# Slab 0's first two tiles taken side by side, and the first layer of slab 1 at later steps

**Trace summary.** How to read it: one execution, slowest core, us unless ns; L and a number is a source line. 1 busy time by engine, 2 the same in 40 slices (tenths; PEclk the granted TensorE clock), 3 DMA queues, 4 the chain that set the end, 5 groups by cost and what they waited for, 6 DMA issues and landing times.

```text
span 238.7 us, 3885 instructions; the slowest of 8 cores (236.1 to 238.7 us)
## 1 busy us (share of the span) xinstructions
PE 231.4 (97%) x1016; PEld 179.5 (75%) x1016; DVE 185.0 (78%) x593; ACT 176.2 (74%) x611; POOL 164.5 (69%) x176
## 2 busy tenths in 40 slices
PE   7997999999999999999999999999999999999996
PEld 7974776777776777876788778877787778888885
DVE  2777986799499867999596986979696729698971
ACT  2358983896697768995799669986899579988622
POOL 4546578488795987899878775586729672968740
PEclk9999999999999999999999999999999999999999
DMA  3494089489893699558755697454406533455200
GB/s 94 101 209 117 16 175 223 103 164 251 196 233 80 130 258 294 98 111 195 210 93 103 143 224 196 77 99 89 87 13 121 99 67 61 88 97 112 56 3 0
DMA packets 13672, 30.36 MB, mean 127 GB/s; under 512 B 2273, under 2 KB 4354, under 8 KB 13650
## 3 DMA queue, kind: packets, MB, share of 16 engines
q0 software_dynamic: 5344, 16.26, 37.1%
q1 hardware_dynamic: 8306, 13.86, 20.2%
HBM read 13.59 MB, written 0.79 MB: 60 GB/s over the span
## 4 chain that ended last, share of the span: by engine, by line
PE 81%; DVE 7%; DMA 5%; ACT 3%; issue 2%; POOL 1%; SPq 0%; DVEq 0%
PE mix L993 23%; PE mix L995 22%; PE mix L994 22%; PE layer_ps L972 9%; DVE prod L808 4%; DMA prod<-in_w 3%; PE layer_ps L964 2%; ACT prod L628 2%; DVE pairs L757 2%; DMA land<-in_table,idx 1%; POOL land L505 1%; PE layer_ps L946 1%; DMA ids_sb<-in_ids_t 1%; PE mix L1084 1%; PE mix L1037 1%
## 5 line engine op out<-in xcount | busy, mean ns | idle before, releaser
L628 ACT ACTIVATE prod<-mix,x 128x128 f32<-128x128 f32 x420 | 116.4, 387 | 29.6 <-PE mix L995 28.4
L808 DVE SCALAR_TENSOR_TENSOR prod<-mix,x,prod 128x128 f32<-128x128 f32 x348 | 95.1, 341 | 28.4 <-ACT prod L628 19.3
L993 PE MATMUL mix<-w_hi,cur_hi 128*128 128x512 f32 x256 | 113.8, 444 | 2.6 <-DVE w_lo L709 2.1
L995 PE MATMUL mix<-w_hi,cur_lo 128*128 128x512 f32 x256 | 100.2, 391 | 0.0
L994 PE MATMUL mix<-w_lo,cur_hi 128*128 128x512 f32 x256 | 100.2, 391 | 0.0
L993 PEld LDWEIGHTS mix<-w_hi,cur_hi 128*128 128x128 f32 x256 | 48.1, 188 | 21.3 <-issue 5.8
L994 PEld LDWEIGHTS mix<-w_lo,cur_hi 128*128 128x128 f32 x256 | 48.2, 188 | 15.4 <-issue 7.0
L995 PEld LDWEIGHTS mix<-w_hi,cur_lo 128*128 128x128 f32 x256 | 48.0, 188 | 10.5
L546 POOL DMA_DIRECT2D prod<-prod x30 | 28.0, 932 | 33.6 <-DVE prod L808 25.7
L555 POOL TENSOR_TENSOR part<-prod 128x512 f32<-128x512 f32 x30 | 47.6, 1586 | 5.0 <-DMA prod<-prod 5.0
L628 ACT ACTIVATE prod<-mix,x_twice 128x128 f32<-128x128 f32 x144 | 40.1, 397 | 11.0 <-PE mix L995 10.8
(11 more groups left out here) (84 smaller groups left out, 128.8 us busy)
## 6 DMA issues: line engine op xcount, KB each, us to landing
prod<-prod POOLq DMA_DIRECT2D x30, 512.0 KB, 5.1
window<-fields_scratch SPq DMA_DIRECT2D x24, 256.0 KB, 5.8
prod<-in_w SPq DMA_DIRECT2D x4, 512.0 KB, 5.9
base<-fields_scratch SPq DMA_DIRECT2D x6, 256.0 KB, 4.1
top<-in_top SPq DMA_DIRECT2D x2, 512.0 KB, 8.8
fields_scratch<-land SPq DMA_DIRECT2D x12, 64.0 KB
base_last<-fields_scratch SPq DMA_DIRECT2D x9, 64.0 KB, 3.4
window_last<-fields_scratch SPq DMA_DIRECT2D x9, 64.0 KB, 2.4
```

What stands on the lines that cost most here:

```text
L628: op = nc.scalar.activation(prod[:, tile % PROD_TILES, i, cols], mix[(n * STEPS + s) % MIX_BANKS][:, cols], ACT.Copy, scale=scale_of(n, j, h))
L808: nc.vector.scalar_tensor_tensor(so_far, mix[(n * STEPS + s) % MIX_BANKS][:, cols], scale_of(n, j, h), so_far, ALU.mult, ALU.add).then_inc ...
L993: nc.tensor.matmul(bank[:], hi, w1_hi[:, cols], start=True, stop=False)
L995: nc.tensor.matmul(bank[:], lo, w1_hi[:, cols], start=False, stop=True).then_inc(mix_done, 1)
```

**Starting point.**

| what | value |
|---|---|
| time, median of 3 runs | 241.42 us (241.27 to 242.05) |
| the profiled execution's own time | 240.64 us |
| its span, slowest core (all cores) | 238.7 us (236.1 to 238.7) |
| granted clock of TensorE, every core | 1.0 |
| busy: TensorE, VectorE, ScalarE, GpSimd | 231.4, 185.0, 176.2, 164.5 us |
| share of TensorE in the chain that ended last | 81% |

**Computes.**

```python
x0 = prev = e                                   # (rows, 32 fields, 32 dims)
for W in (filter_0, filter_1):                  # 32*32 x 128, then 32*128 x 128
    z = einsum('bhd,bmd->bhmd', x0, prev)
    cur = relu(einsum('bpd,pn->bnd', z.reshape(b, h * m, d), W[0]))
    prev = cur
    outs.append(cur)
z = sum(concatenate(outs, axis=1), axis=-1)     # 256 numbers a row
h = maximum(concatenate([z, dense_ctx]) @ W_top1 + b_top1, 0)
y = maximum(h @ W_top2 + b_top2, 0) @ W_top3
```

**Modification.** Slab 0's steps now take tiles 0 and 1 in turn for each slice of `w1` (`ORDER`); the counts that engines wait for follow that order. Steps 0 and 1 are issued before half 1's first layer, and the banks are numbered from 4. Rounding and subtracting of `w1` are spread over the first steps, and half 1's low part follows step 5. Slab 1's column products, transposes and copies, its first layer, finish and low part move to later steps, as do the pair products of slab 2. Tile 1's roles hold five A in place of four. The parts left out of the diff put `prods_with`, `all_prods`, `macs_with`, `all_macs` and `bank_of` in the place of the earlier counts and bank numbers.

```diff
@@ -50,7 +50,7 @@
 MIX_BANKS = 6
 
 ROLES = ["ADADADAD", "ADADAADA"] * 2
-FIRST_ROLES = ["ADADAADA", "ADADADAD", "ADADADAD", "ADADAADA"]
+FIRST_ROLES = ["ADADAADA", "AADADADA", "ADADADAD", "ADADAADA"]
 LAST_ROLES = ["ADADADAD", "ADADADAD", "ADADADDD", "ADADADAD"]
 PROD_TILES = 4
 MAX_A = max(r.count("A") for r in FIRST_ROLES + ROLES + LAST_ROLES)
@@ -76,14 +76,35 @@
     return [k for k, r in enumerate(roles(tile)) if r == "D"]
 
 
-def prods_before(tile):
-
-    return sum(len(a_steps(i)) for i in range(tile))
-
-
-def macs_before(tile):
-
-    return sum(len(d_steps(i)) for i in range(tile)) * GROUP
+def taken_in_order():
+
+    side_by_side = [(tile, k) for k in range(TILE_STEPS) for tile in range(TILES // 2)]
+    return side_by_side + [(tile, k) for tile in range(TILES // 2, ALL_TILES) for k in range(TILE_STEPS)]
+
+
+ORDER = taken_in_order()
+SCALAR_ORDER = [(tile, k) for tile, k in ORDER if roles(tile)[k] == "A"]
+VECTOR_ORDER = [(tile, k) for tile, k in ORDER if roles(tile)[k] == "D"]
+
+
+def prods_with(tile, i):
+
+    return SCALAR_ORDER.index((tile, a_steps(tile)[i])) + 1
+
+
+def macs_with(tile, i):
+
+    return (VECTOR_ORDER.index((tile, d_steps(tile)[i])) + 1) * GROUP
+
+
+def all_prods(tile):
+
+    return prods_with(tile, -1)
+
+
+def all_macs(tile):
+
+    return macs_with(tile, -1)
 
 
 def additions(tile):
@@ -106,15 +127,15 @@
 }
 
 EARLY_LEAD = {
-    1: LEAD | {"x0": [27], "multiply": [27, 25, 23, 21, 19], "copy": [24, 22, 20, 18, 16],
-               "transpose": [22, 20, 18, 17, 15], "layer 1": [13, 12, 11, 10, 9], "finish": [7], "low": [6],
+    1: LEAD | {"x0": [22], "multiply": [22, 20, 18, 17, 14], "copy": [18, 17, 16, 14, 13],
+               "transpose": [16, 13, 11, 10, 8], "layer 1": [7, 6, 5, 4, 3], "finish": [4], "low": [3],
                "sum": [-17], "pairs": [], "last high": [], "last low": []},
-    EARLY: LEAD | {"pairs": [42, 39, 36, 33, 29], "last high": [27], "last low": [25],
+    EARLY: LEAD | {"pairs": [35, 33, 31, 28, 25], "last high": [23], "last low": [21],
                    "multiply": [], "copy": [], "transpose": []},
     EARLY + 1: LEAD | {"pairs": [50, 46, 42, 40], "multiply": [], "copy": [], "transpose": []},
 }
 LATER_LEAD = LEAD | {"multiply": [], "copy": [], "transpose": []}
-FIRST_SUM_AT = 9
+FIRST_SUM_AT = 20
 SUM2_AT, FIRST_SUM2_AT = 26, 10
 ADD_AT, ADD_LAG = 3, 3
 WARM_UP = [40, 4]
@@ -127,12 +148,13 @@
 HALF_DIM = DIM // HALF_TILES
 GROUPS = HALVES + SLABS - 1
 VECTOR_COPIES = [1, 3]
-W1_HIGH = [0, 2, 4, 6]
-W1_HIGH_AT = {0: 6, 2: 7}
-W1_LOW = [2, 4, 6]
-W1_LOW_AT = {1: [6], 3: [7]}
-W0_LAST_AT = 3
-W0_HIGH_AT, W0_LOW_AT = 8, 17
+EARLY_STEPS = 2
+FIRST_SPLIT_AT = 5
+FIRST_BANK = 4
+W1_HIGH_AT = {1: [2, 3], 2: [4], 3: [5], 4: [6], 7: [7]}
+W1_LOW_AT = {1: [2, 3], 3: [4], 5: [5], 8: [6], 9: [7]}
+W0_LAST_AT = 17
+W0_HIGH_AT, W0_LOW_AT = 22, 25
 MLP_EARLY = [2, 1, 1]
 W1_PIECES = 4
 PIECE_STEPS = TILE_STEPS // W1_PIECES
...
@@ -385,9 +407,13 @@
         def by_row(ap):
             return ap.rearrange("p (b j d) -> p b j d", j=TILES, d=TILE_DIM)
 
+        def bank_of(step):
+
+            return mix[(step + FIRST_BANK) % MIX_BANKS]
+
         def mlp_bank(c):
 
-            return mix[(SLABS * STEPS + c) % MIX_BANKS]
+            return bank_of(SLABS * STEPS + c)
 
         def half_cols(half):
             return slice(half * HALF_COLS, (half + 1) * HALF_COLS)
...
@@ -657,27 +683,23 @@
                 act.wait_ge(sum1_ready, n)
                 nc.scalar.activation(by_row(cur1[:]), by_tile(layer1_ps[:]), ACT.Relu).then_inc(cur1_ready, 1)
 
-            rounded = 0
             for half in range(HALVES):
-                for k in range(rounded, W1_HIGH[half]):
-                    round_w1(k)
-                rounded = W1_HIGH[half]
                 if half > 0:
+                    for k in range(EARLY_STEPS):
+                        round_w1(k)
                     finish_first(half - 1)
                 for t in range(CHUNKS):
                     if t not in VECTOR_COPIES:
                         copy_pairs(0, half, t)
-            for k in range(rounded, W1_HIGH[HALVES]):
-                round_w1(k)
-            finish_first(HALVES - 1)
-            for k in range(W1_HIGH[HALVES], W1_HIGH[HALVES + 1]):
-                round_w1(k)
             for n in range(SLABS):
                 for s in range(STEPS):
-                    if s % TILE_STEPS in a_steps(n * TILES + s // TILE_STEPS):
+                    tile, k = ORDER[n * STEPS + s]
+                    if k in a_steps(tile):
                         multiply(n, s)
-                    if n * STEPS + s in W1_HIGH_AT:
-                        round_w1(W1_HIGH_AT[s])
+                    for late in W1_HIGH_AT.get(n * STEPS + s, []):
+                        round_w1(late)
+                    if n * STEPS + s == EARLY_STEPS - 1:
+                        finish_first(HALVES - 1)
                     if n * STEPS + s == W0_HIGH_AT:
                         round_w0()
                     for later, t in due(n * STEPS + s, "copy"):
@@ -791,21 +813,21 @@
                                         ALU.add).then_inc(sum1_ready, 1)
 
             def multiply_add(n, s):
-                j, k = divmod(s, TILE_STEPS)
-                tile = n * TILES + j
+                tile, k = ORDER[n * STEPS + s]
+                j = tile % TILES
                 i = d_steps(tile).index(k)
                 if s == d_steps(tile)[0] and n >= EARLY:
                     dve.wait_ge(x0_ready, n - EARLY + 1)
                 if i == 0:
-                    dve.wait_ge(prods_done, prods_before(tile) + 1)
+                    dve.wait_ge(prods_done, prods_with(tile, 0))
                 dve.wait_ge(mix_done, n * STEPS + s + 1)
                 for u in range(GROUP):
                     cols = slice(u * UNITS, (u + 1) * UNITS)
                     h = k * GROUP + u
                     so_far = prod[:, tile % PROD_TILES, 0, cols]
                     if i > 0:
-                        dve.wait_ge(macs_done, macs_before(tile) + (i - 1) * GROUP + u + 1)
-                    nc.vector.scalar_tensor_tensor(so_far, mix[(n * STEPS + s) % MIX_BANKS][:, cols],
+                        dve.wait_ge(macs_done, macs_with(tile, i - 1) - GROUP + u + 1)
+                    nc.vector.scalar_tensor_tensor(so_far, bank_of(n * STEPS + s)[:, cols],
                                                    scale_of(n, j, h), so_far,
                                                    ALU.mult, ALU.add).then_inc(macs_done, 1)
 
@@ -870,22 +892,20 @@
             nc.vector.tensor_tensor(w0_tail[0:LAST_FIELDS, :], tails[:, 0, :], tails[:, 1, :], ALU.add).then_inc(w0_ready, 1)
             turn_half(0)
             copy_half(0)
+            low_w1(0)
             turn_half(1)
-            for k in range(W1_LOW[0]):
-                low_w1(k)
+            split_first(0)
             copy_half(1)
-            split_first(0)
-            for k in range(W1_LOW[0], W1_LOW[1]):
-                low_w1(k)
-            split_first(1)
-            for k in range(W1_LOW[1], W1_LOW[2]):
-                low_w1(k)
+            low_w1(1)
             for n in range(SLABS):
                 for s in range(STEPS):
+                    taken, taken_k = ORDER[n * STEPS + s]
                     j, k = divmod(s, TILE_STEPS)
                     tile = n * TILES + j
-                    if k in d_steps(tile):
+                    if taken_k in d_steps(taken):
                         multiply_add(n, s)
+                    if n * STEPS + s == FIRST_SPLIT_AT:
+                        split_first(1)
                     for late in W1_LOW_AT.get(n * STEPS + s, []):
                         low_w1(late)
                     if k == ADD_AT and tile >= ADD_LAG:
@@ -976,18 +996,21 @@
                                      start=False, stop=True).then_inc(layer1_done, 1)
 
             def layer2(n, s):
-                j, k = divmod(s, TILE_STEPS)
                 step = n * STEPS + s
+                tile, k = ORDER[step]
+                j = tile % TILES
                 if n == 0 and k == 0 and j % HALF_TILES == 0:
                     pe.wait_ge(lo_ready, j // HALF_TILES + 1)
                 elif s == 0:
                     pe.wait_ge(lo_ready, cur1_before(n + 1))
-                if n == 0 and j == 0:
+                if tile == 0:
                     pe.wait_ge(w1_low, k + 1)
+                if 0 < step < EARLY_STEPS:
+                    wait_copied(0, 1, step - 1)
                 if step >= MIX_BANKS:
                     who, count = bank_taken(step - MIX_BANKS)
                     pe.wait_ge(prods_done if who == "A" else macs_done, count)
-                bank = mix[step % MIX_BANKS]
+                bank = bank_of(step)
                 hi, lo = cur1_hi[:, n % 2, j * P:(j + 1) * P], cur1_lo[:, n % 2, j * P:(j + 1) * P]
                 cols = slice(k * STEP_COLS, (k + 1) * STEP_COLS)
                 nc.tensor.matmul(bank[:], hi, w1_hi[:, cols], start=True, stop=False)
```

(33 more changed lines are left out.)

**Effect.** Faster: a run takes 0.81% less time than it did.

The changed kernel takes 239.79 us (median of 5 runs, 239.62 to 240.08) where the kernel before took 241.42 us: a ratio of 0.9919, 95% interval 0.9899 to 0.9940, so 1.6 us faster. The profiled execution took 240.08 us; its cores' spans are 234.9 to 237.9 us (before 236.1 to 238.7), with a granted clock of 1.0 on every core. Times are medians of fast runs; a few runs of about 271 us, in which the cores of one half of the chip show a lower clock, are left out.

The account below looks back on a forecast made before the run. TensorE, busy 97% of the span, was taken to bound the kernel, so idle time removed near the start reaches the end. 2.1 - 0.3 - 0.2 = 1.6 us gained gave 239.8 us, range 238.7 to 241.4.

Parts of the forecast that it names:

- Waits for slices: Slab 0's start: step 16 starts near 28.7 us instead of 30.8, 2.1 us gained, about 0.9 us of waiting left.
- the halved demand: Slab 0, tiles side by side: a `w1` slice serves two steps (1.39 us); its low part costs VectorE 0.68 us.
- the two early steps: Steps 0 and 1 start near 14.6 us and fill TensorE's wait for half 1's copies.
- Slab 1 finished late: Slab 1's first layer ends three steps before slab 1, not nine; finishing passes and low part cost 0.3 us.
- Slab 2's later pair products: They come later, where VectorE was busy 6.00 of 6 us; six banks soak up most, 0.2 us lost.
- The way to a slower end: ScalarE and VectorE several steps behind at slab 1 hold TensorE over 3 us: 242.8 us; chance of slower 0.12.

**Why the prediction was right.**

The prediction said 239.8 us; 239.79 was measured. The main cause of the 1.6 us is the end of TensorE's waits for rounded weight slices in slab 0: steps 2 to 8 took 6.69 us before and take 4.11 us now (medians of cores), which is six steps at 0.69 us without a gap. That main step is the predicted one. In the medians of cores 2.7 us were gained by step 16 and 0.1 us around slab 1's start, 0.6 us were lost from step 56 to 64 and 0.54 us at the end. That the sum came out to a hundredth is luck: one term was too small, the loss at the end was not foreseen, and errors cancelled.

- **Waits for slices, said to give 2.1 us.** Right in kind, too small: 2.7 us by step 16, counted without the transposes that moved. It had half 1's first layer end near 18.2 us, and step 2 starts at 17.77; it left 0.9 us of waiting for the last slices and banks, and steps 8 to 16 take 6.36 us, where eight steps and one group of transposes need 6.1. This term of the sum was mis-sized.
- **Where that gain comes from.** It named the halved demand (one slice for two steps) and let the two early steps fill a wait. The runs show that no part does it alone. With steps 0 and 1 put behind half 1's first layer the kernel took 240.78 us against 240.61 for the one before: the rounding stands behind steps 0 and 1 in ScalarE's program, and slices 2 and 3 were rounded 2.0 us later. With slab 0's new order but all work for later slabs in its old steps it took 243.46 us against 241.72: VectorE made slab 1's columns between products and low parts, and TensorE waited for them, 0.9 and 1.2 us on one core and 3.1 us on the slowest, where VectorE had also waited 2.04 us for a load. With the later steps alone, on the old order, it took 240.66 us against 240.61.
- **Slab 1 finished late, said to cost 0.3 us.** Step 32 comes 1.08 us after step 31 (0.87 before), but steps 32 to 34 then take 1.27 us (1.61 before), so nothing was lost. The 0.3 us did not follow from its own terms either: 1.1, 1.1 and 0.68 us against 2.1 us leave 0.8 us. The slowest core did wait 0.7 us at step 32. Shortly before, a subtraction of VectorE took 3.05 us there, beside an addition of GpSimd, and 0.42 us on the other seven cores; no run tested that this made the wait.
- **Slab 2's later pair products, said to cost 0.2 us.** Steps 34 to 56 take 19.03 us (19.04 before): nothing. What was lost, 0.6 us from step 56 to 64, is one pair product of slab 3 that did not move in the program, but now starts 0.3 to 0.7 us into an addition of GpSimd on five cores of eight (1.54 to 1.95 us) and 0.7 us ahead of one on a sixth (1.32 us), where it takes 0.68 us alone. Before, one core of eight met this. Moved by one step it met at most the end of the addition, and 56 to 64 fell from 7.00 to 6.30 us. Why its place against GpSimd shifted was not tested.
- **Not in the prediction: 0.54 us at the end.** Tile 1's extra step for ScalarE took four scalings from VectorE's program, so its instruction fetch of 8 KB, which fell 7.5 us ahead of step 255, now falls 5.3 us ahead of it, inside the last addition by DMA. Six tiny memsets at the start of VectorE's program put it back, and the end was 11.8 us again (12.3). The time of that kernel, 239.57 us against 240.61, does not resolve the 0.5 us.
- **The way to a slower end,** ScalarE and VectorE too far behind when slab 1 must be finished, did not come about, but it was real: with slab 1's work back in its old steps and a small subtraction of VectorE left at step 25, TensorE waited 3.1 us at step 32 of the slowest core and the kernel took 244.05 us against 240.61.

The Trainium skill, SBUF — State Buffer, section Who interferes with whom, says that a VectorE instruction with two SBUF inputs contends with a GpSimd instruction that reads SBUF, and that issue order decides who blocks. The traces agree: a pair product of VectorE that began 0.3 us into an addition of GpSimd ended 0.6 us after it, and one that began 0.1 us ahead of it took 0.75 us.

What stays open: why core 1 of the changed kernel waits 0.5 us for a slice at step 14 where seven cores do not; by how much the time alone would fall with the instruction fetch moved, since 0.5 us lies within the interval of that run; and what the spread of the slices, the new bank numbers and tile 1's roles each gave, since no run changes one of them alone. The gain itself depends on the kernel before, whose time was 241.42, 240.61 and 241.72 us in three groups of runs, while the changed kernel was measured in the first of them alone.

**What to carry to other kernels.**

When engines with in-order queues feed a bottleneck, a reordering is worth only what the queues allow: list, for each engine, what stands in front of the item that is waited for, and move that too. In this kernel the gain at the start survived to the end only as far as the phase between VectorE and GpSimd did not turn a short operation into a long one, so compare durations of the same row before and after, not only waits. Look at the step times of all cores: the slowest core's trace alone shows a gain of 0.8 us and nothing lost from step 56 to 64 (6.92 us before, 6.89 after), because that core had met the collision before too.

**What the runs showed of the hardware.**

- VectorE's subtraction of 32 by 256 elements took 0.42 us on seven cores of the changed kernel and 3.05 us on the eighth, where an addition of GpSimd (1.72 us) ran during it. It took 1.2 us in the kernel before, and 1.77 to 3.17 us in the run with slab 1's work in its old steps. VectorE's additions onto a product, which have one input in PSUM, took 0.33 to 0.36 us each in every kernel (four in 1.1 us).
- With an instruction fetch of 8 KB inside it, a DMA of 512 KB took 3.37 to 3.38 us from its first packet to its last on the eight cores, where it took 2.77 to 2.88 us before, and the kernel's end became 0.54 us longer. The Trainium skill, Runtime: NRT & Kernel Launch, section Instruction fetch mechanics, calls the cost of crossing a block of instructions mostly hidden; here moving one fetch changed the end by 0.54 us, through a DMA that ran beside it, and the measurement decides.
- TensorE's granted clock fell from 2.4 to 1.2 GHz behind waits on some cores. With slab 1's work in its old steps core 2 waited 3.1 us at step 32, and its clock then was

```profile
50.00:53.00 3.00, 2.08 (x7) 1.46 (x8) 3.00 (x10) 1.09 (x4) 2.47 (x4) 0.94 0.91 161
53.00:56.00 3.00, 3.00 (x8) 2.32 (x8) 2.79 (x10) 1.20 (x5) 2.57 (x3) 0.50 0.98 296
```

  while core 1, which waited 1.7 us there, kept 1.00. The steps from 34 to 56 took core 2 20.64 us in place of 19.04.
